# Attention scores over 128 lanes with grouped columns, a six-slot weight ring, and an earlier load of the next stage's weights

## The chip, the cores and the metric

One core of a Trainium2 chip runs the whole program in one launch. The metric is the device time of a run in microseconds. The engines are called PE (TensorE), ACT (ScalarE), DVE (VectorE), POOL (GpSimd) and SP (SyncE, which here only issues DMAs).

## The reference

A batch of B = 1024 rows passes an encoder pair, a small attention, an interference step and a top network. The changed part is the attention, over N = 4 tokens of D = 512 features, with H = 8 heads of HD = 64, and complex inputs sr and si:

```python
qr = heads(sr @ Wq_r.T + bq_r); qi = heads(si @ Wq_i.T + bq_i)
kr = heads(sr @ Wk_r.T + bk_r); ki = heads(si @ Wk_i.T + bk_i)
vr = heads(sr @ Wv_r.T + bv_r); vi = heads(si @ Wv_i.T + bv_i)
ar = einsum('bhnd,bhmd->bhnm', qr, kr) + einsum('bhnd,bhmd->bhnm', qi, ki)
ai = einsum('bhnd,bhmd->bhnm', qi, kr) - einsum('bhnd,bhmd->bhnm', qr, ki)
w = softmax(sqrt(ar ** 2 + ai ** 2 + 1e-08) * HD ** (-0.5), axis=-1)
out_r = einsum('bhnm,bhmd->bhnd', w, vr); out_i = einsum('bhnm,bhmd->bhnd', w, vi)
attn_r = out_r @ Wo_r.T + bo_r; attn_i = out_i @ Wo_i.T + bo_i
```

Every product is made of three: each operand is split into a high part (fp32r) and a low rest, and hi·hi, hi·lo and lo·hi are added up in PSUM (mm3, lines 41 to 43).

## The kernel before, in words

The program has five stages one behind the other, each a block of its own with a written-out order for every engine: two encoder layers (`encoder_first_layer`, `encoder_second_layer`), `attention`, `interaction_products` and `interference_and_top`. Between them data go through scratch tensors in HBM: `sT` (the encoder's output) into attention, `oT` out of it, `RI` out of `interaction_products`.

`attention` works in NBLK = 16 blocks of BLK = 64 batch rows. All 8 PSUM banks serve each of its phases in turn, so that each phase waits until the one before has emptied the banks. PE's order (lines 854 to 866) is:

```python
            projections(0, True)
            values(0)
            with pe.Fori(0, NBLK - 1) as i:
                scores(i)
                projections(i + 1, False)
                sums(i, True)
                values(i + 1)
```

- `projections(b)`: Q and K of both parts, feature-major (features on lanes, 4 tokens x 64 rows as 256 columns): 8 banks j of 2 x 4 x 3 products. ACT adds the bias and writes the high parts (`projections_hi`, line 878), DVE the low parts (`projections_lo`, line 927). For the imaginary keys DVE also writes a negated copy (line 935, `neg_done`).
- `values(b)`: V with batch rows on lanes, 4 banks of 4 x 3 products with 512 columns; ACT copies them out (`values_copy`, line 887).
- `scores(i)` (line 837): head by head; a head's 64 features lie on one half of the lanes, real and imaginary parts in tiles of their own. For each pair of heads, group g of 32 batch rows (the columns of parity g, read with a stride of 2) and n (real q, imaginary q), 64-lane products run alternately on the upper and lower half. A block has 4 x 2 x 2 x 3 x 2 = 96.
- DVE picks the matching batch rows out of the 128x512 score banks (`pick_scores`, lines 944 and 952), and together with ACT does the softmax and `spread_weights` (lines 986 and 990).
- `sums(i)` (line 852): attention-weighted values, 4 banks. A bank's lane halves hold real and imaginary parts, and the tile `o` wants them crossed for odd heads, so ACT (`sums_hi`, line 895) and DVE (`sums_lo`, line 1000) take two 64-lane instructions for each bank.

SP's order in the block loop is `load_s(i + 1)`, `store_o(i)`. `load_s(b)` (line 754) waits for `val_done` of the block before, since the four tiles `s` have one buffer; it issues four DMAs of 512 KB: s_rhi, s_rlo, s_ihi, s_ilo. The first two gate the real projections. `store_o(i)` (line 761) waits for `sum_lo` and issues two DMAs of 1 MB.

`WeightSplit` loads weights piece by piece into raw slots, ACT writes hi (line 641) and DVE lo (line 645). The 12 pieces of attention go through 4 slots in the tile `ri`; a later piece waits until its slot is used. The next stage's 5 pieces (`d_split`: bv, then four of Wo) use the same tile: four are loaded at attention's end, the fifth in `interaction_products`. That stage then loads `oT` (`load_o`, line 1089) and the interaction weights (`load_w`, line 1080, tile wi_raw); DVE's `mix_weights(0)` (lines 1240 and 1243) stands ahead of the bias sum (line 1296), on which PE's first large product waits.

## Time and profile before

| what | value |
|---|---|
| median of 3 runs | 3326.98 us (3326.91 to 3331.83) |
| the profiled execution | 3325.58 us, span 3324.0 us, mean granted clock 0.971 |
| PE busy | 3136.4 us, 94% of the span, 16400 matmuls |
| DVE busy | 1474.2 us, 44% |
| ACT busy | 995.8 us, 30% |
| attention, from its first matmul to its last sum | about 1560 to 2368 us |

The span runs from the first to the last instruction; the rest of the profiled execution lies around it. Busy shares are averages over all five stages. The idle time shown in brackets is that ahead of the first instruction of a line, with what ended it.

### The profile page before, as it was taken

What the parts mean: (1) busy time and instruction counts of PE and PEld (TensorE: products, weight loads), DVE (VectorE), ACT (ScalarE), POOL (GpSimd) and SP (SyncE); (2) the same over time, 40 slices, a digit from 0 to 9 for tenths busy, and PEclk for the clock granted to TensorE, in tenths of its full rate; (3) what the DMA queues carried; (4) which work ended last, traced back from release to release, by engine and by line L of the source; (5) the groups of instructions that cost most, each with busy time, mean ns of one, the idle gap of its engine ahead of it and who ended that gap; (6) DMA issues with size and microseconds to landing.
All of it is one profiled execution on the core that took longest, in us unless ns stands there. A gap on an engine that the chain in (4) does not pass through costs nothing. (4 is left out here: it accounts for less than half of the span.)

```text
span 3324.0 us, 42334 instructions
## 1 busy us (share of the span) xinstructions
PE 3136.4 (94%) x16400; PEld 2631.1 (79%) x16400; DVE 1474.2 (44%) x2390; ACT 995.8 (30%) x1606; POOL 209.6 (6%) x275
## 2 busy tenths in 40 slices
PE   9999999998999999997999999999699999678886
PEld 7888888886888888886999999999688888346565
DVE  3222222223521152123666666656434433688882
ACT  3111111113511163123333333333232322444432
POOL 4000000000101130110000000000000000000000
PEclk9999999999999999998999999999699999889998
DMA  5222222233523373346212221221443332311000
GB/s 169 79 76 76 76 79 76 76 102 105 177 73 102 98 207 107 98 121 186 78 73 79 101 78 74 101 92 60 152 145 134 124 129 82 111 70 57 34 30 7
DMA packets 138970, 323.12 MB, mean 97 GB/s; under 512 B 22784, under 2 KB 55568, under 8 KB 132752
## 3 DMA queue, kind: packets, MB, share of 16 engines
q1 hardware_dynamic: 114032, 240.23, 21.7%
q0 software_dynamic: 24864, 81.89, 8.3%
q8 instruction: 47, 0.77, 0.1%
q14 instruction: 27, 0.22, 0.0%
HBM read 219.31 MB, written 102.76 MB: 97 GB/s over the span
## 5 line engine op out<-in xcount | busy, mean ns | idle before, releaser
L41 PE MATMUL psum<-w_hi,x_hi 128*128 128x512 f32 x1152 | 449.2, 390 | 7.6 <-DVE w_lo L205 7.6
L42 PE MATMUL psum<-w_lo,x_hi 128*128 128x512 f32 x1152 | 449.1, 390 | 0.0
L43 PE MATMUL psum<-w_hi,x_lo 128*128 128x512 f32 x1152 | 449.0, 390 | 0.0
L41 PE MATMUL psum<-h_hi,w_hi 128*128 128x512 f32 x1024 | 400.7, 391 | 3.5 <-DVE s_lo L502 3.2
L43 PE MATMUL psum<-h_hi,w_lo 128*128 128x512 f32 x1024 | 399.1, 390 | 0.0
L42 PE MATMUL psum<-h_lo,w_hi 128*128 128x512 f32 x1024 | 399.0, 390 | 0.0
L205 DVE TENSOR_TENSOR w_lo<-w_raw,w_hi 128x512 fp32r<-128x512 f32 x144 | 99.0, 692 | 559.9 <-ACT w_hi L171 559.7
L475 DVE TENSOR_TENSOR w_lo<-w_raw,w_hi 128x512 fp32r<-128x512 f32 x176 | 121.5, 691 | 441.5 <-ACT w_hi L417 440.8
L171 ACT ACTIVATE w_hi<-w_raw 128x512 fp32r<-128x512 f32 x144 | 90.8, 631 | 603.4 <-PE psum L43 603.4
L41 PEld LDWEIGHTS psum<-w_hi,x_hi 128*128 128x128 f32 x1152 | 216.8, 188 | 52.8 <-DVE x_lo L220 7.6
L42 PEld LDWEIGHTS psum<-w_lo,x_hi 128*128 128x128 f32 x1152 | 216.8, 188 | 45.1
L43 PEld LDWEIGHTS psum<-w_hi,x_lo 128*128 128x128 f32 x1152 | 216.8, 188 | 45.0
L417 ACT ACTIVATE w_hi<-w_raw 128x512 fp32r<-128x512 f32 x176 | 110.8, 630 | 466.3 <-PE psum L43 456.2
L41 PEld LDWEIGHTS psum<-h_hi,w_hi 128*128 128x128 f32 x1024 | 192.7, 188 | 44.1 <-issue 3.6
L43 PEld LDWEIGHTS psum<-h_hi,w_lo 128*128 128x128 f32 x1024 | 192.7, 188 | 40.4
L42 PEld LDWEIGHTS psum<-h_lo,w_hi 128*128 128x128 f32 x1024 | 192.7, 188 | 39.5
L944 DVE TENSOR_TENSOR picked<-psum,mask 128x512 f32<-128x512 f32 x128 | 87.0, 690 | 177.0 <-PE psum L837 168.7
L41 PE MATMUL psum<-s_rhi,wc_hi 128*128 128x256 f32 x512 | 147.6, 288 | 17.4 <-DMA s_rlo<-sT_scratch 17.4
L41 PE MATMUL psum<-wi_hi,attn_hi 128*128 128x512 f32 x384 | 149.5, 389 | 0.0
L43 PE MATMUL psum<-wi_hi,attn_lo 128*128 128x512 f32 x384 | 149.5, 389 | 0.0
L42 PE MATMUL psum<-wi_lo,attn_hi 128*128 128x512 f32 x384 | 149.4, 389 | 0.0
L43 PE MATMUL psum<-s_rhi,wc_lo 128*128 128x256 f32 x512 | 145.9, 285 | 0.0
(239 smaller groups left out, 6163.9 us busy)
## 6 DMA issues: line engine op xcount, KB each, us to landing
w_raw<-in_w SPq DMA_DIRECT2D x320, 256.0 KB, 2.7
y_scratch<-y_rows POOLq DMA_DIRECT2D x64, 256.0 KB, 2.3
z<-y_scratch POOLq DMA_DIRECT2D x16, 1024.0 KB, 6.1
oT_scratch<-o_hi SPq DMA_DIRECT2D x16, 1024.0 KB, 3.9
oT_scratch<-o_lo SPq DMA_DIRECT2D x16, 1024.0 KB, 5.9
oT_hi<-oT_scratch SPq DMA_DIRECT2D x16, 1024.0 KB, 10.3
oT_lo<-oT_scratch SPq DMA_DIRECT2D x16, 1024.0 KB, 11.7
ri_in<-RI_scratch SPq DMA_DIRECT2D x8, 2048.0 KB, 7.8
```

What stands on the lines that cost most here:

```text
L41: pe.matmul(out, a_hi, b_hi, start=start, stop=False)
L42: pe.matmul(out, a_hi, b_lo, start=False, stop=False)
L43: return pe.matmul(out, a_lo, b_hi, start=False, stop=stop)
L171: act.activation(w_hi[:, k % RING, :], w_raw[:, k % RING, :], ACT.Copy).then_inc(w_hi_done, 1)
L205: dve.tensor_tensor(w_lo[:, k % RING, :], w_raw[:, k % RING, :], w_hi[:, k % RING, :].bitcast(F32), ALU.subtract).then_inc(w_lo_done, 1)
L417: act.activation(w_hi[:, k % RING, :], w_raw[:, k % RING, :], ACT.Copy).then_inc(w_hi_done, 1)
L475: dve.tensor_tensor(w_lo[:, k % RING, :], w_raw[:, k % RING, :], w_hi[:, k % RING, :].bitcast(F32), ALU.subtract).then_inc(w_lo_done, 1)
L944: dve.tensor_tensor(picked[:, j % 2, :, :], bank[:, j, :].rearrange("p (m b) -> p m b", b=NV), mask[:, :].unsqueeze(1).broadcast_to((P, 16 ...
```

## The change

The scores' operands are laid out anew. A head's real and imaginary features now share the 128 lanes of one column set (`q`, and `k` with c = 0), so that a score is one product of 128 lanes in place of two of 64. The weights and biases of the imaginary Q and K are permuted on the host (`crossed`), so that each projection's lane half already lies where it is wanted. The second set of keys (`k` with c = 1: minus the imaginary keys and the real ones, on the exchanged halves) is written by ACT (`turned_keys`), from the other lane half. It takes the place of DVE's negation. Columns are sorted by group when they are written (`by_group` reads PSUM with a stride of 2), so that PE reads them in a row. A block's scores are 8 x 2 x 3 = 48 products.

- Each projection bank is evacuated in four 64-lane instructions (side x d) instead of two of 128 lanes, on ACT and on DVE.
- `oT` and `o` keep the parts in the order in which a bank has them; `sum_piece` needs one 128-lane instruction per bank on each engine. `load_o` exchanges the halves instead: eight DMAs of 64 lanes for four of 128.
- The weight ring has six slots (four in the space of `o`, two in `wt`).
- The d_split slots: bv in a tile of its own, four of Wo in the space of `s`, all loaded after the last block's values. `ri` moves into the later stage.
- One semaphore counts the constants' loads of all stages.

```diff
-def sum_pieces(psum, o, j):
+def by_group(x):
+
+
+    return x.rearrange("p (n b g) -> p g n b", n=N, g=2)
+
+
+def sum_piece(psum, o, j):
 
 
 
     g, odd = j // 2, j % 2
-    for half in range(2):
-        lanes = slice(half * HD, (half + 1) * HD)
-        src = psum[lanes, j, :].rearrange("p (d n q) -> p d n q", n=N, q=32)
-        yield o[lanes, :, half ^ odd, :, g:BLK:2].rearrange("p n d q -> p d n q"), src
+    src = psum[:, j, :].rearrange("p (d n q) -> p d n q", n=N, q=32)
+    return o[:, odd, :, :, g:BLK:2].rearrange("p n d q -> p d n q"), src
+
+
+def head_halves(x, m, dt):
+
+
+
+    cross = m // 2
+    for side in range(2):
+        lanes = slice(side * HD, (side + 1) * HD)
+        yield lanes, x[lanes, 2 * dt + (side ^ cross)]
...
-        w_hi = sb("wc_hi", [P, 6, DT, 512], F32R)
-        w_lo = sb("wc_lo", [P, 6, DT, 512], F32R)
-        split = WeightSplit(chip, "c_w", [t["ri"][:, i, :, :].rearrange("p c f -> p (c f)") for i in range(4)], [
-            (t["wqkv"][m, :, kt:kt + 2, :].rearrange("p k f -> p (k f)"), 1024)
-            for m in range(6) for kt in (0, 2)])
...
-        s = [[sb(f"s_{e}{part}", [P, DT, N, BLK], F32R) for part in ("hi", "lo")] for e in "ri"]
-
-
-        q_r = [sb(f"q_r_{part}", [P, DT, N, BLK], F32R) for part in ("hi", "lo")]
-        q_i = [sb(f"q_i_{part}", [P, DT, N, BLK], F32R) for part in ("hi", "lo")]
-        k3 = [sb(f"k3_{part}", [P, DT, 3, N, BLK], F32R) for part in ("hi", "lo")]
-
-
-        v = sb("v", [P, G, DT, 4, HD])
-        wt = sb("wt", [P, 2 * G, DT, N * NV])
-        o = [sb(f"o_{part}", [P, N, 2, DT, BLK], F32R) for part in ("hi", "lo")]
...
+        w_hi = sb("wc_hi", [P, 6, DT, 512], F32R)
+        w_lo = sb("wc_lo", [P, 6, DT, 512], F32R)
+        v = sb("v", [P, G, DT, 4, HD])
+        wt = sb("wt", [P, 2 * G, DT, N * NV])
+        with nc.sbuf_tensor("wc_raw", [P, 4, 1024], F32) as wc_raw:
+            slots = [wc_raw[:, a, :] for a in range(4)]
+        o = [sb(f"o_{part}", [P, 2, N, DT, BLK], F32R) for part in ("hi", "lo")]
+        slots += [wt[:, 2 * a:2 * a + 2].rearrange("p j d q -> p (j d q)") for a in range(2)]
+        split = WeightSplit(chip, "c_w", slots, [
+            (t["wqkv"][m, :, kt:kt + 2, :].rearrange("p k f -> p (k f)"), 1024)
+            for m in range(6) for kt in (0, 2)])
+        split.into([(w_hi[:, m, kt:kt + 2, :].rearrange("p k f -> p (k f)"),
+                     w_lo[:, m, kt:kt + 2, :].rearrange("p k f -> p (k f)")) for m in range(6) for kt in (0, 2)])
+
+        s = [[t["s_tiles"][2 * e + part][:, :].rearrange("p (d n q) -> p d n q", d=DT, n=N)
+              for part in range(2)] for e in range(2)]
+
+
+        q = [sb(f"q_{part}", [P, H, G, N, 32], F32R) for part in ("hi", "lo")]
+        k = [sb(f"k_{part}", [P, 2, H, G, N, 32], F32R) for part in ("hi", "lo")]
+
+
         def dest(x, m, dt):
 
-            return (q_r[x][:, dt], k3[x][:, dt, 1], q_i[x][:, dt], k3[x][:, dt, 0])[m].rearrange("p n q -> p (n q)")
-
-        consts_loaded = chip.sem("c_consts_loaded")
+            return list(head_halves(k[x][:, 0] if m % 2 else q[x], m, dt))
...
             def store_o(i):
                 sp.wait_ge(sum_lo, 4 + 4 * (i + 1))
                 for part in range(2):
-                    sp.dma_start(t["oT"][part, i].rearrange("p n e d q -> p (n e d q)"),
-                                 o[part][:, :, :, :, :].rearrange("p n e d q -> p (n e d q)").bitcast(F32))\
+                    sp.dma_start(t["oT"][part, i].rearrange("p a n d q -> p (a n d q)"),
+                                 o[part][:, :, :, :, :].rearrange("p a n d q -> p (a n d q)").bitcast(F32))\
...
             with sp.Fori(0, NBLK - 1) as i:
                 load_s(i + 1)
                 store_o(i)
-            sp.wait_ge(split.lo_done, 12)
-            for j in range(4):
+            t["d_split"].load(sp, 0)
+            sp.wait_ge(val_done, 4 * NBLK)
+            for j in range(1, 5):
                 t["d_split"].load(sp, j)
             store_o(NBLK - 1)
...
             def scores(i):
 
 
-                pe.wait_ge(neg_done, 4 * (i + 1))
+                pe.wait_ge(turned_done, 8 * (i + 1))
                 for jj in range(4):
                     g, dtp = jj // 2, jj % 2
-                    for j in (2 * jj, 2 * jj + 1):
+                    for odd in range(2):
+                        j = 2 * jj + odd
                         if j < 4:
                             pe.wait_ge(sum_lo, 4 * i + j + 1)
                         else:
                             pe.wait_ge(val_copied, 4 * i + j - 4 + 1)
-                    for d in range(2):
-                        dt = 2 * dtp + d
-                        for n, (q, first) in enumerate(((q_r, 1), (q_i, 0))):
-                            for x, y in ((0, 0), (0, 1), (1, 0)):
-                                for odd in range(2):
-                                    lanes = slice(odd * HD, (odd + 1) * HD)
-                                    ks = k3[y][lanes, dt, first:first + 2].rearrange("p c n q -> p c (n q)")[:, :, g::2]
-                                    mm = pe.matmul(bank[:, 2 * jj + odd, 256 * d:256 * d + 256],
-                                                   group(q[x][lanes, dt], g), ks,
-                                                   start=(n, x, y) == (0, 0, 0), stop=(n, x) == (1, 1))
-                                    if (d, n, x) == (1, 1, 1):
-                                        mm.then_inc(score_done, 1)
+                        for d in range(2):
+                            h = 2 * (2 * dtp + d) + odd
+                            qs = [q[x][:, h, g].rearrange("p n b -> p (n b)") for x in range(2)]
+                            ks = [k[x][:, :, h, g].rearrange("p c n b -> p c (n b)") for x in range(2)]
+                            mm = mm3(pe, bank[:, j, 256 * d:256 * d + 256], qs[0], qs[1], ks[0], ks[1], True, True)
+                        mm.then_inc(score_done, 1)
...
-                    for d in range(2):
-                        dt = 2 * pair + d
-                        a = act.activation(dest(0, m, dt), bank[:, j, d * 256:(d + 1) * 256], ACT.Identity,
-                                           bias=bqk[:, m, dt:dt + 1])
+                    for side in range(2):
+                        for d in range(2):
+                            dt = 2 * pair + d
+                            lanes, dst = dest(0, m, dt)[side]
+                            a = act.activation(dst, by_group(bank[lanes, j, d * 256:(d + 1) * 256]), ACT.Identity,
+                                               bias=bqk[lanes, m, dt:dt + 1])
                     a.then_inc(proj_hi, 1)
+
+            def turned_keys(b):
+
+                for x, done in ((0, proj_hi), (1, proj_lo)):
+                    for pair in range(2):
+                        act.wait_ge(done, 8 * b + 7 + pair)
+                        for side, sign in ((0, -1.0), (1, 1.0)):
+                            lanes, other = (slice(y * HD, (y + 1) * HD) for y in (side, 1 - side))
+                            act.activation(k[x][lanes, 1, 4 * pair:4 * pair + 4].rearrange("p h g n b -> p (h g n b)"),
+                                           k[x][other, 0, 4 * pair:4 * pair + 4]
+                                           .rearrange("p h g n b -> p (h g n b)").bitcast(F32),
+                                           ACT.Copy, scale=sign).then_inc(turned_done, 1)
...
@@ -891,9 +918,8 @@
                 act.wait_ge(o_stored, 32 * (i + 1))
                 for j in range(4):
                     act.wait_ge(sum_done, 4 * i + j + 1)
-                    for dst, src in sum_pieces(bank, o[0], j):
-                        a = act.activation(dst, src, ACT.Copy)
-                    a.then_inc(sum_hi, 1)
+                    dst, src = sum_piece(bank, o[0], j)
+                    act.activation(dst, src, ACT.Copy).then_inc(sum_hi, 1)
...
             for j in range(12):
                 split.hi(act, j)
-            act.wait_ge(consts_loaded, 16)
+            act.wait_ge(consts_loaded, 48)
             projections_hi(0)
+            turned_keys(0)
             values_copy(0)
             with act.Fori(0, NBLK - 1) as i:
                 softmax(i)
                 projections_hi(i + 1)
+                turned_keys(i + 1)
                 sums_hi(i)
                 values_copy(i + 1)
...
-                    for d in range(2):
-                        dt = 2 * pair + d
-                        a = dve.scalar_tensor_tensor(out=dest(1, m, dt), in0=bank[:, j, d * 256:(d + 1) * 256],
-                                                     scalar=bqk[:, m, dt:dt + 1], in1=dest(0, m, dt).bitcast(F32),
-                                                     op0=ALU.add, op1=ALU.subtract)
+                    for side in range(2):
+                        for d in range(2):
+                            dt = 2 * pair + d
+                            (lanes, hi), (_, lo) = dest(0, m, dt)[side], dest(1, m, dt)[side]
+                            a = dve.scalar_tensor_tensor(out=lo, in0=by_group(bank[lanes, j, d * 256:(d + 1) * 256]),
+                                                         scalar=bqk[lanes, m, dt:dt + 1], in1=hi.bitcast(F32),
+                                                         op0=ALU.add, op1=ALU.subtract)
                     a.then_inc(proj_lo, 1)
-                    if m == 3:
-                        dve.wait_ge(proj_lo, 8 * b + j + 1)
-                        for x in range(2):
-                            k_i, k_n = (k3[x][:, 2 * pair:2 * pair + 2, c].rearrange("p d n q -> p d (n q)") for c in (0, 2))
-                            dve.tensor_scalar(k_n, k_i.bitcast(F32), -1.0, None, ALU.mult).then_inc(neg_done, 1)
...
-                    for (lo, src), (hi, _) in zip(sum_pieces(bank, o[1], j), sum_pieces(bank, o[0], j)):
-                        a = dve.tensor_tensor(lo, src, hi.bitcast(F32), ALU.subtract)
-                    a.then_inc(sum_lo, 1)
+                    (lo, src), (hi, _) = sum_piece(bank, o[1], j), sum_piece(bank, o[0], j)
+                    dve.tensor_tensor(lo, src, hi.bitcast(F32), ALU.subtract).then_inc(sum_lo, 1)
...
+        ri = sb("ri", [P, 4, 2, 512])
         wo = [sb(f"wo_{part}", [P, 2, DT, 512], F32R) for part in ("hi", "lo")]
         bv = [sb(f"bv_{part}", [P, 2, DT, 2], F32R) for part in ("hi", "lo")]
-        ri = t["ri"]
...
@@ -1086,11 +1110,12 @@
                     sp.wait_ge(attn_done, 8 * u)
                 for e in range(2):
                     for part in range(2):
-                        sp.dma_start(o[part][:, e, :, :, :].rearrange("p b d q -> p b (d q)").bitcast(F32),
-                                     t["oT"][part, half * 8:half * 8 + 8, :, n, e].rearrange("b p d q -> p b (d q)"))\
-                            .then_inc(o_loaded[e], 16)
-
-            split.load(sp, 4)
+                        for side in range(2):
+                            lanes = slice(side * HD, (side + 1) * HD)
+                            sp.dma_start(o[part][lanes, e, :, :, :].rearrange("p b d q -> p b (d q)").bitcast(F32),
+                                         t["oT"][part, half * 8:half * 8 + 8, lanes, e ^ side, n]
+                                         .rearrange("b p d q -> p b (d q)")).then_inc(o_loaded[e], 16)
+
             sp.wait_ge(t["o_stored"], 32 * (NBLK // 2 + 1))
             load_o(0, 0, True)
             load_w(0)
...
-                        pe.wait_ge(o_loaded[e], 32 * (u + 1))
...
+        t["consts_loaded"] = chip.sem("consts_loaded")
...
-        t["oT"] = chip.scratch("oT_scratch", (2, NBLK, P, N, 2, DT, BLK))
+        t["oT"] = chip.scratch("oT_scratch", (2, NBLK, P, 2, N, DT, BLK))
...
-        with nc.sbuf_tensor("ri", [P, 4, 2, 512], F32) as ri:
-            t["ri"] = ri
+        with ExitStack() as mem:
+            bv_raw = mem.enter_context(nc.sbuf_tensor("bv_raw", [P, 16], F32))
+            with nc.sbuf_tensor("wo_raw", [P, 4, 1024], F32) as wo_raw:
+                pass
+            s_mem = mem.enter_context(ExitStack())
+            s_tiles = [s_mem.enter_context(nc.sbuf_tensor(f"s_{e}{part}", [P, DT * N * BLK], F32R))
+                       for e in "ri" for part in ("hi", "lo")]
+            t["s_tiles"] = s_tiles
             t["d_split"] = WeightSplit(
-                chip, "d_wo", [ri[:, i, :, :].rearrange("p c f -> p (c f)") for i in range(4)],
+                chip, "d_wo", [bv_raw[:, :]] + [wo_raw[:, i, :] for i in range(4)],
                 [(d["bv"].rearrange("p e d c -> p (e d c)"), 16)] +
                 [(d["wo"][e, :, kt:kt + 2, :].rearrange("p k f -> p (k f)"), 1024)
                  for e in range(2) for kt in (0, 2)])
             attention(nc, chip, t)
+            s_mem.close()
...
     def crossed(w):
         return w.reshape(4, 2, 64, -1)[:, ::-1].reshape(w.shape)
+
+    flips = dict(q_r=False, k_r=False, q_i=True, k_i=True, v_r=False, v_i=False)
+    d["wqkv"] = np.stack([rows((crossed(L["W" + m]) if flips[m] else L["W" + m]).T) for m in names])
+    d["bqk"] = np.stack([column(crossed(L["b" + m]) if flips[m] else L["b" + m]) for m in names[:4]], 1)
```

## Rows read from the trace of the kernel before

**Rows 1.** Page: its first line.

```profile
span 3324.0 us, 42334 instructions
```

**Rows 2.** Windows: busy us (x instructions), clock, DMA share, GB/s; attention blocks, its tail.

```profile
core 0: us, PE busy (x) PEld busy (x) DVE busy (x) ACT busy (x) POOL busy (x), PEclk, DMA share, GB/s
...
1598.50:2345.00 746.50, 746.50 (x5591) 697.36 (x5592) 464.48 (x1072) 257.35 (x482) 0.00 (x0) 1.00 0.23 87
...
2372.00:2386.00 14.00, 12.82 (x60) 12.82 (x61) 3.49 (x3) 1.69 (x2) 0.00 (x0) 0.50 1.04 327
```

**Rows 3.** Timeline of PE, one block: start, us, what, shape, xcount.

```profile
1943.15 0.49 PE L837 MATMUL psum<-k_hi,q_r_hi 64*128 64x256 f32 x2
1943.46 0.41 PE L837 MATMUL psum<-k_lo,q_r_hi 64*128 64x256 f32 x2
...
1954.38 0.39 PE L41 MATMUL psum<-s_rhi,wc_hi 128*128 128x256 f32 x1
...
1977.52 3.74 PE L852 MATMUL psum<-wt,v 128*128 128x128 f32 x32
1981.01 0.48 PE L41 MATMUL psum<-wc_hi,s_rhi 128*128 128x512 f32 x1
...
1992.38 0.49 PE L837 MATMUL psum<-k_hi,q_r_hi 64*128 64x256 f32 x2
```

**Rows 4.** Timeline of PE: two products of only 2 columns, at clock 0.50.

```profile
2374.27 0.35 PE L43 MATMUL psum<-bv_hi,wo_lo 128*128 128x2 f32 x1
2374.48 0.35 PE L41 MATMUL psum<-bv_hi,wo_hi 128*128 128x2 f32 x1
```

**Rows 5.** Timeline of ACT, the same block.

```profile
1960.13 1.55 ACT L878 ACTIVATE q_r_hi<-psum,bqk 128x256 fp32r<-128x256 f32 x4
...
1978.61 5.17 ACT L895 ACTIVATE o_hi<-psum 64x512 fp32r<-64x512 f32 x8
```

**Rows 6.** Timeline of DVE, the same block.

```profile
1946.21 1.29 DVE L944 TENSOR_TENSOR picked<-psum,mask 128x512 f32<-128x512 f32 x2 [9.60 <-PE psum L837]
...
1964.08 2.50 DVE L990 TENSOR_TENSOR wt<-wgt_t,mask 128x512 f32<-128x512 f32 x4
1966.49 1.65 DVE L927 SCALAR_TENSOR_TENSOR q_r_lo<-psum,bqk,q_r_hi 128x256 fp32r<-128x256 f32 x4
...
1980.18 5.66 DVE L1000 TENSOR_TENSOR o_lo<-psum,o_hi 64x512 fp32r<-64x512 f32 x8
```

**Rows 7.** Timeline of SP's DMA issues, the same block.

```profile
1986.00 0.36 SPq L761 DMA_DIRECT2D oT_scratch<-o_hi  x1
1986.54 0.35 SPq L761 DMA_DIRECT2D oT_scratch<-o_lo  x1
1992.62 0.35 SPq L754 DMA_DIRECT2D s_rhi<-sT_scratch  x1
```

**Rows 8.** Timeline of SP's DMA issues: attention's last store.

```profile
2368.33 0.35 SPq L761 DMA_DIRECT2D oT_scratch<-o_hi  x1
```

**Rows 9.** DMA, eight blocks: issues, KB each, median us to landing.

```profile
oT_scratch<-o_hi SPq DMA_DIRECT2D x8, 1024.0 KB, 3.9
oT_scratch<-o_lo SPq DMA_DIRECT2D x8, 1024.0 KB, 5.9
s_rhi<-sT_scratch SPq DMA_DIRECT2D x8, 512.0 KB, 3.6
s_rlo<-sT_scratch SPq DMA_DIRECT2D x8, 512.0 KB, 4.3
```

**Rows 10.** Timeline of PE, first block: start of the values.

```profile
1587.23 0.48 PE L41 MATMUL psum<-wc_hi,s_rhi 128*128 128x512 f32 x1 [1.19 <-DVE q_i_lo L927]
```

**Rows 11.** Timeline of ACT, start of the stage behind attention.

```profile
2369.70 2.93 ACT L641 ACTIVATE wo_hi<-ri 128x1024 fp32r<-128x1024 f32 x3
2378.15 1.06 ACT L641 ACTIVATE wo_hi<-ri 128x1024 fp32r<-128x1024 f32 x1 [5.52 <-DMA ri<-in_wo]
```

**Rows 12.** Timeline of DVE, the same start.

```profile
2396.68 2.29 DVE L1240 TENSOR_TENSOR wi_raw<-wi_raw 128x2048 f32<-128x2048 f32 x1 [16.22 <-DMA wi_raw<-in_wint]
```

More of the change, by code:

```diff
@@ L1008, in _ @@
             dve.wait_ge(mask_done, 1)
-            dve.wait_ge(consts_loaded, 16)
+            dve.wait_ge(consts_loaded, 48)
             projections_lo(0)
@@ L1292, in _ @@
             dve.sem_inc(r_done, 4)
-            dve.wait_ge(consts_loaded, 16)
+            dve.wait_ge(consts_loaded, 64)
             mix_weights(0)
```

20 lines of the change are left out of this document (9 added, 11 removed).

## The prediction

 So a block costs what PE needs, unless something new comes on top. The timeline of PE splits one block, from the first score of block i at 1943.15 to that of the next at 1992.38: 49.23 us [rows 3]. Scores take 1954.38 - 1943.15 = 11.23, projections 23.14 (192 products, 0.1205 each), sums 3.49, values 11.37. The timelines of ACT and DVE show where these stand in that block [rows 5, 6], those of SP when a store and the next load are issued [rows 7], the DMA view how long they take [rows 9]. The last groups are the first block's start and the next stage's.
>
> **Scores on PE.** Before, the two half-lane products of a pair start together (one row, x2) and a pair takes 1943.46 to the next such step, 0.23 us by the 48 pairs in 11.23 us [rows 3]. A 128-lane product of the same 256 columns takes 0.1205 in the projections. What makes a pair cost two? A product of only 2 columns at half clock (1.2 GHz) still takes 0.21 us [rows 2, 4], which is 0.105 at full clock: that is the stationary operand's load, and a pair has two of them (2 x 0.115 = 0.23). After, 48 products each have one load and 256 columns in a row, as the projections do: 48 x 0.1205 + 0.1 = 5.88. PE gains 5.35 a block, and its own cycle becomes 43.88. Bounds: 0.23 a product (no gain) to 0.105 (6.1 gained); I take the projections' row, the same shape.
>
> The Trainium skill (TensorE: Matmul & The Clock Gate, Why this matters for your kernels) says that small products on distinct row groups run concurrently and that one of few rows takes as long as one of 128. By it alone the pair already costs one product, and packing would gain nothing on PE; by the rows it gains 5.35 a block. The trace agrees that the pair starts together, but its pitch is double.
>
> **ACT.** Each projection bank gets four evictions of 64 lanes and 256 columns for two. Lanes do not set the price in the rows (64x512: 5.17 / 8 = 0.65), so I take four as the row of four, 1.55 us [rows 5]. That is under PE's 2.89 a bank. The reading of PSUM with a stride of 2 is not in the trace: nothing added is one bound; the other is that each column costs double, +0.2 us an instruction (256 columns more, from 0.47 of 256 and 0.65 of 512). I take nothing, nearest to the strided writes of o_hi, which cost no more than their columns. New are eight copies of 64x1024 across lane halves: pitch (2.93 - 1.06) / 2 = 0.935 [rows 11], 7.5 us a block. Bounds: 0.65, the price of 512 columns, and 1.87, two passes. `sums_hi` falls from 5.17 to 2.6. All fits in ACT's idle time, but not its order: sums_hi stands behind the copies, which stand behind the last projection.
>
> **DVE.** From its first pick at 1946.21 to the end of wt at 1966.58 are 20.4 us [rows 6]; the first bank is now ready 1.0 after the scores' start (6 products + 0.3), not 3.06. wt ends at 21.4, then 8 x 1.57 for the low parts (four in 1.65): 33.9 after the scores' start. ACT wants the last of them only at about 36, so this lies beside it, with 2 us of cover. The negation goes, sums_lo halves (5.66 to 2.8).
>
> **The load of s: where a new wait comes.** It waits for val_done and may be hidden only by the scores. Before: s_rhi issued at 1992.62, s_rlo 0.53 later, landing in 4.3 [rows 7, 9], so 5.1 after the scores' start of 1992.38, with 11.23 of cover. Alone it would just fit in 5.88. But the store of o is issued at 1986.00 and has landed at 1986.54 + 5.9 = 1992.44, before the load starts [rows 7, 9]. That gap closes. I follow the chain from the projections' start:
>
> - projections 23.14, their last end 0.16, ACT's eviction of the last bank 1.55: 24.85
> - eight copies: 7.5; four sums_hi at 0.65: 2.6; the last sums_lo: 0.7; issue of the store 0.16 (1985.84 to 1986.00 before): 35.8
> - store landed 0.54 + 5.9 = 6.44 later; behind it 1 MB of s at 1.26 us for 0.5 MB (stores 2.54 per MB, loads 0.53 + 4.3 - 3.6 = 1.23 per half): 8.95
> - hand-overs between engines, some 0.3: 45.1 in all, and then the next projections start.
>
> This cycle is longer than PE's 43.88, so it sets the block: 49.23 - 45.1 = 4.1 saved, in 14 blocks. The first has no store ahead and saves 5.35. Sum: 57.4 + 5.35 = 62.8. Bounds of the last term: fully overlapped (PE's 43.88 rules), or as at attention's end, where 0.5 MB of Wo behind the store is used 2378.15 - 2368.33 = 9.8 us after the store's issue [rows 8, 11]; with another 0.5 MB 11.1, a cycle of 47.2. I take 8.95, as both of its rates are rows of these same transfers.
>
> **Ends of the stage.** Six slots bring the weights earlier, but the first block's values wait only 1.19 us [rows 10] and DVE's doubled evictions stand ahead of them: 0.5 gained (0 to 1.2). The last block has no products to follow, so its chain gains the earlier first bank, 2.06, and the last bank's halved eviction on ACT and DVE, 0.65 + 0.7: 3.4. In the next stage DVE waits 16.2 us for wi_raw [rows 12], the last transfer of a full DMA stretch (327 GB/s [rows 2]). Wo's fifth piece leaves it: -1.3. But the 4.2 MB of oT now come by half-lane DMAs, for which there is no row: at the old rate nothing is lost, at half of it 4.2 MB / 327 GB/s = 12.8 us. I take a third of that, +4.0, since DMAs of both halves stand in the queue together. In later rounds each load has the 33 us of 144 products (at 11.37 / 48 each) to hide behind. The semaphore merges cost nothing: all constants are loaded long before.
>
> The Trainium skill (SBUF — State Buffer, Door 1: The DMA port swizzle) says that lanes 0 to 63 reach 8 of the 16 ports, so a half-lane DMA has half the fabric's rate. By its 435 GB/s I estimate 218, thus 19.3 us for 4.2 MB and +6.5 in place of +4.0. No row here shows it.
>
> **Sum.** 62.8 + 0.5 + 3.4 + 1.3 - 4.0 = 64.0. The profiled execution is 3325.6 us (span 3324.0), hence 3261.6; the median of the runs shown is 1.4 above that execution: **3263 us**.
>
> **Rivals.**
>
> 1. *PE stays the bound* (store and load overlap, or the copies are cheap). 15 x 5.35 = 80.3 in place of 62.8: 3245. For: the chain is only 1.2 us longer than PE's cycle. Against: the transfers share 16 engines that showed no slack. 0.20.
> 2. *Strided evictions or a slower queue.* With +0.2 on DVE's 32 instructions the low parts end at 40.3, the copies at 42.2, the store is issued at 45.7 and the cycle grows by 1 to 2 us: 3284. With the 11.1 us of the last store, 14 x 2.1 lost: 3292. 0.18.
> 3. *No gain on PE*: the pair costs 0.23 by its columns, not by its loads, and so does the packed product. The load stays hidden; only the ends count: 3326. Against it are the 2-column rows and the projections. 0.04.
> 4. *Slower: the crosswise copies.* If moving between lane halves costs ACT two passes, 1.87 us each, the chain grows by 7.5 to 52.6; 14 x 3.4 = 47 lost, 5.4 + 0.5 + 3.4 + 1.3 - 4.0 = 6.6 gained: 3368. It decides from 0.935 + 4.1 / 8 = 1.45 us a copy. For: no row has such a copy. Against: 64-lane and 128-lane evictions cost the same. 0.06.
>
> My forecast (3252 to 3276 by itself) has 0.52. The range, 3240 to 3298, takes in rivals 1 and 2 and leaves out the 0.10 of rivals 3 and 4 and about as much for the tails of the others. A change of 0.2% (6.7 us) is about what a measurement of this kernel tells from none. The forecast and rivals 1 and 2 make faster 0.90; rival 3 lies within the bound for 0.03, and its rest with rival 4 makes slower 0.07.
>
> **What the profile after would show.** L41 to L43 with 128x256 for the scores, at a pitch of 0.12; a block period of 45.1; PE idle about 1.2 us at each projections' start, released by the DMA of s_rlo; store and load issued within 3 us of each other; a landing of s_rlo above 6 us; copies of 64x1024 at 0.94. If the idle time before the projections is absent, rival 1 holds; if the copies show over 1.45, rival 4; if the evictions of 64x256 take over 0.6, rival 2. At the next stage's start wi_raw should land some 31 us after the last store's issue (2396.68 - 2368.33 = 28.4 before). I would be wrong most of all if ACT were late for a cause that I do not see, since each microsecond in that chain counts 14 times.

## The result, and the profile after

The changed kernel takes 3298.38 us (median of 4 runs, 3295.66 to 3301.11), against 3326.94 before: a ratio of 0.9914, interval 0.9900 to 0.9929. It is 28.6 us faster, where 64 were forecast. The profiled execution took 3301.11 us with a span of 3299.6, 24.4 less than that of before. It is the slowest of the four, so sums within the trace are made against 24.4.

The windows of the kernel after answer to [rows 2]: the attention blocks, then from one block its scores, the gap behind them and the first 3.4 us of the projections, and the transfers ahead of the next stage. Columns as in [rows 2].

```profile
core 0: us, PE busy (x) PEld busy (x) DVE busy (x) ACT busy (x) POOL busy (x), PEclk, DMA share, GB/s
1598.50:2324.00 725.50, 671.64 (x4856) 640.44 (x4854) 516.66 (x1205) 439.71 (x789) 0.00 (x0) 0.97 0.24 90
```

```profile
1749.30:1752.00 2.70, 2.70 (x23) 2.70 (x24) 2.56 (x6) 0.00 (x0) 0.00 (x0) 1.00 0.62 255
...
1929.50:1935.30 5.80, 5.80 (x49) 5.71 (x48) 4.54 (x7) 1.88 (x2) 0.00 (x0) 1.00 1.01 359
1935.30:1938.70 3.40, 0.15 (x2) 0.00 (x0) 3.16 (x5) 0.00 (x0) 0.00 (x0) 1.00 1.00 405
1938.70:1942.10 3.40, 3.34 (x15) 3.35 (x16) 3.09 (x7) 0.11 (x1) 0.00 (x0) 0.52 0.50 205
```

```profile
2341.00:2351.00 10.00, 8.43 (x40) 8.43 (x40) 3.79 (x4) 1.96 (x3) 0.00 (x0) 0.50 1.05 248
2351.00:2361.00 10.00, 10.00 (x49) 10.00 (x48) 0.00 (x0) 0.00 (x0) 0.00 (x0) 0.50 1.11 220
2361.00:2371.00 10.00, 2.21 (x11) 2.12 (x10) 1.96 (x1) 0.00 (x0) 0.00 (x0) 0.50 0.76 254
```

In this stretch PE is now idle for 54 of 725.5 us, and its clock is at 0.97 on the mean. 47 of the 54 are fourteen gaps of 3.3 us, one in each block but the first; the other 7 stand behind the last block's scores, which the stretch of [rows 2] did not take in.
The timeline of PE in that block, from one block's first score to the next's, answers to [rows 3]:

```profile
1929.54 0.28 PE L41 MATMUL psum<-k_hi,q_hi 128*128 128x256 f32 x1
...
1929.89 0.28 PE L41 MATMUL psum<-k_hi,q_hi 128*128 128x256 f32 x1
...
1938.76 0.56 PE L41 MATMUL psum<-s_rhi,wc_hi 128*128 128x256 f32 x1 [3.31 <-DMA s_rlo<-sT_scratch]
1939.12 0.42 PE L42 MATMUL psum<-s_rlo,wc_hi 128*128 128x256 f32 x1
```

```profile
1962.25 3.73 PE L865 MATMUL psum<-wt,v 128*128 128x128 f32 x32
1965.74 0.48 PE L41 MATMUL psum<-wc_hi,s_rhi 128*128 128x512 f32 x1
...
1977.02 0.28 PE L41 MATMUL psum<-k_hi,q_hi 128*128 128x256 f32 x1
```

Scores are 48 products at a pitch (the time from one product's start to the next) of 0.12 us and fit in 5.8, as forecast. Behind them stands a gap of 3.3 us that ends with the landing of s_rlo. ACT, DVE and SP in the same block answer to [rows 5 to 7]:

```profile
1962.45 1.67 ACT L893 ACTIVATE k_hi<-psum,bqk 64x256 fp32r<-64x256 f32 x4 [1.05 <-PE psum L43]
1964.15 4.30 ACT L904 ACTIVATE k_hi<-k_hi 64x1024 fp32r<-64x1024 f32 x4
1968.47 4.31 ACT L904 ACTIVATE k_lo<-k_lo 64x1024 fp32r<-64x1024 f32 x4
1972.81 2.18 ACT L922 ACTIVATE o_hi<-psum 128x512 fp32r<-128x512 f32 x4
```

```profile
1973.48 2.48 DVE L1025 TENSOR_TENSOR o_lo<-psum,o_hi 128x512 fp32r<-128x512 f32 x4 [7.54 <-ACT o_hi L922]
```

```profile
1928.63 0.36 SPq L778 DMA_DIRECT2D oT_scratch<-o_hi  x1
1929.17 0.35 SPq L778 DMA_DIRECT2D oT_scratch<-o_lo  x1
1930.04 0.61 SPq L771 DMA_DIRECT2D s_rhi<-sT_scratch  x1
1930.83 1.12 SPq L771 DMA_DIRECT2D s_rlo<-sT_scratch  x1
...
1976.12 0.35 SPq L778 DMA_DIRECT2D oT_scratch<-o_hi  x1
```

The eight copies run from 1964.15 to 1972.78, back to back; only then come the sums, the store (1976.12) and the load. The DMA view of seven blocks answers to [rows 9]: o_lo and above all both halves of s take longer to land than before (5.9, 3.6, 4.3).

```profile
oT_scratch<-o_lo SPq DMA_DIRECT2D x7, 1024.0 KB, 6.9
s_rhi<-sT_scratch SPq DMA_DIRECT2D x7, 512.0 KB, 7.3
s_rlo<-sT_scratch SPq DMA_DIRECT2D x7, 512.0 KB, 7.8
```

In the first block PE waits twice, where [rows 10] has one wait of 1.19 us:

```profile
1568.79 0.39 PE L41 MATMUL psum<-s_rhi,wc_hi 128*128 128x256 f32 x1 [1.44 <-DVE wc_lo L645]
...
1588.87 0.48 PE L41 MATMUL psum<-wc_hi,s_rhi 128*128 128x512 f32 x1 [3.48 <-DVE q_lo L957]
```

At the start of the next stage, the last store, DVE and PE answer to [rows 8, 12]:

```profile
2337.48 0.35 SPq L778 DMA_DIRECT2D oT_scratch<-o_hi  x1
```

```profile
2369.04 2.29 DVE L1265 TENSOR_TENSOR wi_raw<-wi_raw 128x2048 f32<-128x2048 f32 x1 [24.25 <-DMA wi_raw<-in_wint]
```

```profile
2374.11 0.79 PE L41 MATMUL psum<-oT_hi,wo_hi 128*128 128x512 f32 x1 [10.90 <-DVE bo L1321]
```

**Where the 24.4 us came from.** By the first score of each block: the first block starts 1.7 us later (1598.60 before, 1600.26 after); it then takes 42.8 us instead of 49.2 (no store stands ahead of its load), -6.4; the other 14 take 47.71 on the mean instead of 49.22, -21.2; from the last block's first score to the last store 26.5 us instead of 31.4, -4.9; from there to the next stage's first large product 36.6 instead of 33.5, +3.1; the two last stages +3.3, at a slightly lower clock. Sum: -24.4.

### The profile page after: what moved, and what is told of

It is laid out like the page before. It is cut to its first block and busy times, and to the rows that moved or that the text cites. A ratio compares the mean times of both kernels' runs of the same rounds, so it can differ in the third digit from the quotient of the medians.

```text
span 3299.6 us, 41308 instructions
## 1 busy us (share of the span) xinstructions
PE 3058.1 (93%) x15632; PEld 2574.2 (78%) x15632; DVE 1522.9 (46%) x2518; ACT 1187.0 (36%) x1926; POOL 209.1 (6%) x275
## 5 line engine op out<-in xcount | busy, mean ns | idle before, releaser
L41 PE MATMUL psum<-s_rhi,wc_hi 128*128 128x256 f32 x512 | 155.0, 303 | 65.7 <-DMA s_rlo<-sT_scratch 50.7
L41 PEld LDWEIGHTS psum<-s_rhi,wc_hi 128*128 128x128 f32 x512 | 107.5, 210 | 69.3 <-issue 39.1
L42 PE MATMUL psum<-s_rlo,wc_hi 128*128 128x256 f32 x512 | 152.6, 298 | 0.0
```

The lines of the kernel that those rows point to most:

```text
L41: pe.matmul(out, a_hi, b_hi, start=start, stop=False)
L42: pe.matmul(out, a_hi, b_lo, start=False, stop=False)
```

## The experiments

**The cycle through ACT and the store.** A block's length is set by a chain that closes on itself: projections, ACT's evictions and copies, sums, the store, the load behind it, and then the next projections. It can be opened at ACT (first run) or at the load (second). Ratios to the kernel before stand in brackets.

```diff
 # ACT, in the block loop
-                turned_keys(i + 1)
                 sums_hi(i)
+                turned_keys(i + 1)
```

> ACT copies the sums out ahead of the crosswise key copies; nothing else differs from the changed kernel. Theory A (the block is a cycle through ACT: projections, eviction, eight copies at 1.08, sums_hi, sums_lo, store, load behind the store): the store is issued about 28.6 us after the projections' start instead of 37.4, has landed before the load of s is issued, and the load is hidden by the scores. The idle time of 3.3 us before the projections goes, the block falls from 47.5 to about 44.0, and the time from 3298 to about 3249. Theory B (s has one buffer and its load of 5 us is by itself too long for scores of 5.9 us, whatever the store does): the idle time stays at 2 to 3.3 us and the time at 3285 to 3300. Theory C (the granted clock falls after each gap and that is where the gain went): without the gap as A, with it as B.

Measured 3231.04 us (0.9714, 0.9698 to 0.9731).

```diff
 # SP
-                        sp.wait_ge(val_done, 4 * b)
+                        sp.wait_ge(val_done, 4 * b - 2 + 2 * e)
...
-            with sp.Fori(0, NBLK - 1) as i:
-                load_s(i + 1)
-                store_o(i)
+            load_s(1)
+            with sp.Fori(0, NBLK - 2) as i:
+                load_s(i + 2, (0,))
+                store_o(i)
+                load_s(i + 2, (1,))
+            store_o(NBLK - 2)
```

> s_rhi and s_rlo are loaded as soon as the first two value banks are done (the last readers of these tiles), ahead of the store in SP's order; ACT's order stays. Theory A: the load leaves the cycle, 5.7 us earlier and in front of the store; the block is PE's own, about 44.0, and the time about 3249, the same as with the sums first. Theory B: as the load no longer needs the scores' cover, also about 3249, so this run alone does not tell A from B, but with the other it does. If ACT's chain is too long for another reason (the copies gate the scores), the block stays above 46 and the time above 3275.

Measured 3224.25 us (0.9694, 0.9678 to 0.971). Theory A holds in both and B falls: with the buffer and the load as they were, putting the sums first removes the gap. The timeline of SP in the first shows the store now 5.0 us ahead of the load instead of 1.4, so that little of it is left when the load begins. In six of the 15 blocks the projections still start 0.1 to 0.5 us late, and in five of these six they then take 22.7 us instead of 21.8:

```profile
1938.24 0.35 SPq L778 DMA_DIRECT2D oT_scratch<-o_hi  x1
...
1943.22 0.35 SPq L771 DMA_DIRECT2D s_rhi<-sT_scratch  x1
```

Both are faster than their 3249, because PE's own cycle is shorter than I had it. With the early load each of the last 14 blocks takes 42.30 us: scores 5.75, projections 21.78, sums 3.49, values 11.28. Its timeline of PE, the first product of a block's projections and of its sums:

```profile
1945.60 0.29 PE L41 MATMUL psum<-s_rhi,wc_hi 128*128 128x256 f32 x1
```

```profile
1967.38 0.83 PE L868 MATMUL psum<-wt,v 128*128 128x128 f32 x6
```

The changed kernel's projections, behind a gap, take 22.7 to 24.8 us, 23.70 on the mean: 1.9 a block, 27 us in all, is lost behind the gap, not in it. Where the clock rows show the lower level, a product takes 0.21 us for the first 2.6 to 6 us (3.4 in most blocks); where they show 1.00, in one block, the pitch is 0.118 instead of 0.113 for all 192 products.

**The store's share of the load.**

```diff
 # SP, store_o: a quarter of o_lo
+                    n = (2048, 512)[part]
-                    sp.dma_start(t["oT"][part, i].rearrange("p a n d q -> p (a n d q)"),
-                                 o[part][:, :, :, :, :].rearrange("p a n d q -> p (a n d q)").bitcast(F32))\
+                    sp.dma_start(t["oT"][part, i].rearrange("p a n d q -> p (a n d q)")[:, 0:n],
+                                 o[part][:, :, :, :, :].rearrange("p a n d q -> p (a n d q)")[:, 0:n].bitcast(F32))\
```

> The second store of each block writes a quarter of o_lo, and the next stage reads the high part in place of the low one, so the low parts of the attention's output are left out. Theory A with transfers served in the order of issue: 0.75 MB less stands ahead of the load, at 2.5 us per MB 1.9 us; s_rlo lands 1.9 us earlier after the store's issue, and as the cycle runs through it, the block falls from 47.5 to 45.6 and the time by 14 x 1.9 = 27 us, to about 3271. Theory B: no effect of the store, 47.5 and 3298.

Measured 3263.88 us (one run), 34.5 below the changed kernel. From the store's issue to the projections' start are 8.65 us instead of 10.13, so 1.5 of the expected 1.9 came off there. The store's share of the load's wait is shown by this. The gap shrank to 1.8 us in the block below and 2.0 on the mean, and projections of 21.9 us in 8 of the 14 blocks gave the rest.

```profile
1911.57 0.35 SPq L779 DMA_DIRECT2D oT_scratch<-o_hi  x1
```

```profile
1920.22 0.38 PE L41 MATMUL psum<-s_rhi,wc_hi 128*128 128x256 f32 x1 [1.83 <-DMA s_rlo<-sT_scratch]
```

**The price of a copy.**

```diff
-                                           k[x][other, 0, 4 * pair:4 * pair + 4]
+                                           k[x][lanes, 0, 4 * pair:4 * pair + 4]
```

> The key copies read the lane half they write, not the other; the second set of keys is not exchanged. If crossing the halves is what costs ACT 1.08 us a copy instead of the 0.94 pitch of 128-lane copies of the same 1024 columns, the eight copies fall from 8.6 to 7.5 us and the block from 47.5 to 46.4, 15 us in all, to about 3283. If the price comes from the 64-lane form or from alternating between the halves, nothing changes: 47.5 and 3298.

Measured 3296.58 us (one run): nothing changes. The timeline of ACT has the same 4.30 us for four copies as the kernel after, so crossing the lane halves is free. What is left is the 64-lane form itself or the change of lanes between neighbours; these were not told apart.

```profile
1962.87 4.30 ACT L904 ACTIVATE k_hi<-k_hi 64x1024 fp32r<-64x1024 f32 x4
```

**Why a pair of score products had cost 0.23 us.** Two kernels from the one before: the columns of both operands (q, which is loaded as the stationary one, and k, which moves past it) in a row, and pairs taken apart.

```diff
-                                    ks = k3[y][lanes, dt, first:first + 2].rearrange("p c n q -> p c (n q)")[:, :, g::2]
+                                    ks = k3[y][lanes, dt, first:first + 2].rearrange("p c n q -> p c (n q)")[:, :, g * 128:g * 128 + 128]
...
-                                                   group(q[x][lanes, dt], g), ks,
+                                                   q[x][lanes, dt].rearrange("p n q -> p (n q)")[:, g * 128:g * 128 + 128], ks,
```

> The kernel before, its paired score products of 64 lanes kept, but reading 128 columns in a row in place of every second one (the groups of batch rows are mixed up, so the scores are others). Theory A (a pair costs two loads of the stationary operand): 0.23 us a pair as before, scores 11.2 us, 3327. Theory B (a pair runs side by side and the stride of 2 halves its rate): 0.12 a pair, scores 5.8, a block 43.9, and 3327 - 15 x 5.4 = 3246 if nothing else gets in the way.

Measured 3243.94 us (one run): theory B, not mine. Scores take 5.95 us with the same 96 products of 64 lanes, and with the same 96 loads.

```diff
+                    for odd in range(2):
-                    for d in range(2):
+                        for d in range(2):
...
-                                for odd in range(2):
```

> The kernel before, with the same 96 score products of 64 lanes, but first the 12 of one lane half and then the 12 of the other, so that none has a partner beside it. Theory A (the loads bound a pair): 0.115 to 0.12 a product, scores 11.2 to 11.5 us, 3325 to 3332. Theory B (a pair runs side by side, at half rate because of its columns): 0.23 a product, scores 22 us, about 3327 + 15 x 11 = 3490.

Measured 3447.62 us (one run). Within one lane half a product has a pitch of 0.23 us, twice what theory A allows; where the last products of one half meet the first of the other, they run side by side (the two rows at 1884.68), so scores take 17 us, not 22. Timeline of PE in that kernel:

```profile
1883.30 0.41 PE L837 MATMUL psum<-k_hi,q_r_lo 64*128 64x256 f32 x1
1883.53 0.40 PE L837 MATMUL psum<-k_hi,q_i_hi 64*128 64x256 f32 x1
...
1884.68 0.41 PE L837 MATMUL psum<-k_hi,q_r_lo 64*128 64x256 f32 x1
1884.68 0.48 PE L837 MATMUL psum<-k_hi,q_r_hi 64*128 64x256 f32 x1
```

The pitch of 0.23 us stays when the granted clock falls to 0.50 later in the same scores, as the windows and the timeline show. Products in a row go from 0.12 to 0.21 us at that level (the kernel after, from 1938.76). So the stride's price does not follow the clock; that it lies in the reading of the operand is a conclusion from this, not a measurement:

```profile
1882.80:1886.00 3.20, 3.20 (x19) 3.00 (x19) 0.19 (x1) 1.88 (x2) 0.00 (x0) 1.00 0.59 191
...
1892.00:1899.50 7.50, 7.50 (x44) 7.47 (x42) 4.83 (x8) 0.00 (x0) 0.00 (x0) 0.50 0.00 0
```

```profile
1892.61 0.41 PE L837 MATMUL psum<-k_hi,q_r_lo 64*128 64x256 f32 x1
...
1892.84 0.41 PE L837 MATMUL psum<-k_hi,q_i_hi 64*128 64x256 f32 x1
```

Taken together: lane halves run side by side, and at the higher clock a column stride of 2 doubles the time of a product. Both operands had the stride, and no run took it from one of them alone. The loads of the stationary operand in the kernel before (timeline of PEld, start of a block's scores) speak for the moving one: the second starts 0.12 us after the first, though both are strided, so a strided load need not take 0.23.

```profile
1943.15 0.19 PEld L837 LDWEIGHTS psum<-k_hi,q_r_hi 64*128 64x128 f32 x2 [0.36 <-issue]
1943.27 0.19 PEld L837 LDWEIGHTS psum<-k_lo,q_r_hi 64*128 64x128 f32 x2
```

**The grouped columns alone,** done in full:

```diff
-        q_r = [sb(f"q_r_{part}", [P, DT, N, BLK], F32R) for part in ("hi", "lo")]
+        q_r = [sb(f"q_r_{part}", [P, DT, G, N, 32], F32R) for part in ("hi", "lo")]
...
-                        a = act.activation(dest(0, m, dt), bank[:, j, d * 256:(d + 1) * 256], ACT.Identity,
+                        a = act.activation(dest(0, m, dt), by_group(bank[:, j, d * 256:(d + 1) * 256]), ACT.Identity,
...
-                                    ks = k3[y][lanes, dt, first:first + 2].rearrange("p c n q -> p c (n q)")[:, :, g::2]
+                                    ks = k3[y][lanes, dt, first:first + 2, g].rearrange("p c n b -> p c (n b)")
```

> The kernel before with one part of the change alone: the columns of Q and K are sorted by group when they are evacuated (PSUM read with a stride of 2, the 16 evictions of 128 lanes kept), and the paired 64-lane products read them in a row. No packing over 128 lanes, no crosswise copies, no new ring. The theory left by the run with columns in a row (the stride of 2 was the whole price of the scores): scores 5.95 us, a block 43.94, no gap, 3244. Rival (the strided reading of PSUM costs ACT or DVE its price again): evictions of 128x256 over 0.47 us, the store late, a gap ahead of the projections, above 3260.

Measured 3244.25 us (0.9757, 0.974 to 0.9773): 81 us faster than before, and 54 faster than the whole change. The timelines of PE and ACT:

```profile
1903.98 0.28 PE L841 MATMUL psum<-k_lo,q_r_hi 64*128 64x256 f32 x2
1904.10 0.28 PE L841 MATMUL psum<-k_hi,q_r_lo 64*128 64x256 f32 x2
```

```profile
1918.65 1.55 ACT L882 ACTIVATE q_r_hi<-psum,bqk 128x256 fp32r<-128x256 f32 x4
```

A pair now starts every 0.12 us, and four evictions of 128 lanes that read PSUM with a stride of 2 take 1.55 us, the very figure of [rows 5].

**The half-lane loads.**

```diff
-                        for side in range(2):
-                            lanes = slice(side * HD, (side + 1) * HD)
-                            sp.dma_start(o[part][lanes, e, :, :, :].rearrange("p b d q -> p b (d q)").bitcast(F32),
-                                         t["oT"][part, half * 8:half * 8 + 8, lanes, e ^ side, n]
+                        sp.dma_start(o[part][:, e, :, :, :].rearrange("p b d q -> p b (d q)").bitcast(F32),
+                                     t["oT"][part, half * 8:half * 8 + 8, :, e, n]
```

> The changed kernel, but oT is loaded by four DMAs of 128 lanes instead of eight of 64, without the exchange of the halves (which is left out). Theory A (half-lane DMAs reach half of the ports): in the stretch after the last store the rate returns from 220 to 254 GB/s to about 330, and the first large product of the next stage comes 4 to 5 us earlier after that store (36.6 us with the halves, 33.5 in the kernel before with one more piece of Wo): 3298 to about 3294. Theory B (only SP's extra issues cost): at most 1 us.

Measured 3290.34 us (0.9890, 0.9873 to 0.9906), 8.0 below the changed kernel. In its trace the first large product comes at 2364.81, 28.5 us after the last store at 2336.35, instead of 36.6, and the stretch of 10 us that had 220 GB/s now has 410. Theory A, and more than it expected.

```profile
2364.81 0.79 PE L41 MATMUL psum<-oT_hi,wo_hi 128*128 128x512 f32 x1 [2.50 <-DVE bo L1319]
```

```profile
2349.00:2359.00 10.00, 10.00 (x49) 10.00 (x48) 0.00 (x0) 0.00 (x0) 0.00 (x0) 0.50 1.06 410
```

28.5 us is also 5.0 less than the 33.5 of the kernel before, which has whole lanes too, but one more piece of Wo in this stretch.

**Why the projections became faster.** The same products have a pitch of 0.1200 us before, and 0.1133 after, in the first block already. Two runs come first: in one all tiles of attention are shifted by 64 bytes (the edit shown), in the other the tiles s are placed ahead of the weights.

```diff
+        sb("pad", [P, 16])
         w_hi = sb("wc_hi", [P, 6, DT, 512], F32R)
```

> The kernel before with an unused tile of 64 bytes per lane ahead of attention's tiles, which only shifts their addresses; the moving tile s comes to a multiple of 256 bytes, where it lies in the changed kernel, too. Before, the projections' products have a pitch of 0.1200 us, in the changed kernel the same products have 0.1133 where no gap stands ahead of them. Theory A (the place of the tiles in the memory sets it): pitch 0.1133, projections 21.8 instead of 23.1 us, a block 47.9, and 3327 - 20 = 3307. Theory B (it is a state that the 64-lane products ahead leave behind): 0.1200 and 3327.

Measured 3326.87 us (1.0001, 0.9991 to 1.0011).

> The kernel before with the tiles s placed ahead of the weights in the memory, as in the changed kernel, and nothing else. Theory A (the distance or order of the moving and the stationary tile sets the projections' pitch): 0.1133 instead of 0.1200, a block 47.9, 3307. Theory B (the place is not the cause): 0.1200, 3327.

Measured 3326.44 us (1.0001, 0.9991 to 1.0011). In both the projections stay at 23.13 us. Then unused bytes between the weights and s:

```diff
+        sb("pad", [P, 80])
         s = [[sb(f"s_{e}{part}", [P, DT, N, BLK], F32R) for part in ("hi", "lo")] for e in "ri"]
```

> The kernel before with an unused tile of 320 bytes per lane between the weights and s. In the slow cases so far the moving tile and the stationary one lie a multiple of 8192 bytes apart (98304 in the kernel before, 16384 with s first), in the fast one 22848. Theory A (such a distance makes the two reads of PE collide): pitch 0.1133, projections 21.8 us, a block 47.9, and 3326 - 20 = 3306. Theory B (something else of the changed kernel): 0.1200 and 3326.

Measured 3313.79 us (0.9963, 0.9949 to 0.9977), with projections of 21.87 us in 8 of the 15 blocks and 22.72 (a pitch of 0.118) in the other 7. Two rows of its timeline of PE, the first products of a block's projections and sums:

```profile
1751.68 0.38 PE L41 MATMUL psum<-s_rhi,wc_hi 128*128 128x256 f32 x1
```

```profile
1773.55 1.72 PE L853 MATMUL psum<-wt,v 128*128 128x128 f32 x14
```

> As the run with 320 bytes between the weights and s, but 64 bytes. If any distance off the multiple of 8192 does, 0.1133 and 3306; if the distance must be larger than that, 0.1200 and 3326.

Measured 3307.70 us (one run); projections 21.88 and 22.72 in turn. So where s lies relative to the weights, the two tiles that PE reads together, changes the pitch. With 98304 or 16384 bytes from the first tile of the one to the first of the other it was 0.1200 in every block; with 64 or 320 bytes added to the 98304, or at the 22848 of the changed kernel, it was 0.1133 or 0.118. No other distances were tried, and why these differ is not shown.

**Mended versions.** The changed kernel with both cures (sums first, early load), and with this in the next stage:

```diff
-            mix_weights(0)
             dve.wait_ge(bias_done, 1)
...
             dve.wait_ge(bias_ready, 1)
+            mix_weights(0)
```

> The changed kernel with the sums ahead of the key copies, the load of s_r ahead of the store, and in the next stage DVE's bias sum ahead of the mixing of the weights. The first two together cannot give more than PE's own cycle of 42.3, which the early load alone has reached (3224). The third: the first large product of the next stage waited 10.9 us for DVE, which was waiting for wi_raw; it can now start right behind the bias products: 10 us less, 3214. If the oT tiles are not there yet by then, half of it, 3219.

Measured 3214.50 us (0.9661, 0.9644 to 0.9677), the fastest of all. The timeline of PE: the first large product waits 0.63 us for DVE, not 10.9.

```profile
2291.46 0.79 PE L41 MATMUL psum<-oT_hi,wo_hi 128*128 128x512 f32 x1 [0.63 <-DVE bo L1323]
```

> The kernel before with grouped columns only (pairs kept), the tiles s first, the load of s_r ahead of the store, and the bias sum ahead of the mixing. Grouped columns give 3244, the bias sum 8 us of the wait of 8.0: 3236; if the place of s also brings the projections to 0.1133, another 20: 3216. A rival to the changed layout: if it comes within 10 us of the mended changed kernel without 128-lane packing, the packing itself is worth nothing here.

Measured 3237.23 us (0.9734, 0.9717 to 0.975). This is the kernel before with grouped columns, s first, the early load and the same edit of the next stage. s first leaves the projections at 23.13 here too. These 1.35 us a block, 0.2 in the scores (5.95 for 5.76) and 0.1 in the values make 24.6 in 15 blocks; the measured distance to the other one is 22.7. Grouped columns with bytes between weights and s were not tried.

> The mended changed kernel with the same 320 bytes between q and k, which lie 16384 bytes apart there. Theory A: the scores fall from 0.1200 to 0.1133 a product, 5.76 to 5.44 us a block, 5 us in all: 3214 to 3209. Theory B: no change.

Measured 3224.84 us (0.9689, 0.9673 to 0.9705), 10 slower than without the bytes. The scores fell only to 5.66 us, and the projections behind them took 22.61 instead of 21.78. Why a phase goes on at 0.118 or 0.113 depending on how it was entered stays open.

## Why the prediction was wrong

The direction was right, and so was what comes to bound a block: a gap behind the scores that ends with the DMA of s_rlo, in a cycle through ACT's copies and the store. The size was not: 28.6 us for 64. The step that failed is the length of that cycle, forecast as 45.1 us and measured as 47.7 (point 3). The reason given for PE's gain was wrong as well, though its number held (point 1).

1. **Scores on PE: the number held by luck, the reason did not.** 5.88 us forecast, 5.8 measured. I had laid the pair's 0.23 us to two loads of the stationary operand. Taking the stride away halves it with all 96 products and loads in place (3243.94 us), and unpaired products still have 0.23 each. The sentence of the Trainium skill that I had weighed against it (TensorE: Matmul & The Clock Gate, Why this matters for your kernels: small products on distinct row groups run concurrently) was the right one. The packing gives PE 0.2 us a block (5.75 for 5.95); grouping the columns gives the other 5.3. I had named the columns as the cause only together with "no gain", in rival 3, and had not seen that the change takes that cause away too.
2. **PE's own cycle** was put at 43.88 us and is 42.30: the projections run at 0.1133 where the tiles lie otherwise, and the values at 11.28. This gain was missed, and it is also why the two cures gave more than expected.
3. **The load behind the store**, the term of 45.1 us, is 47.71 on the mean. In the block shown (47.49) its parts are: projections 23.49 for 23.14; copies 8.63 for 7.5; from the copies' end to the store's issue 3.34 for 3.46; from there to the projections' start 10.13 for 8.95. The two mis-sized terms are the copies, 1.08 us each where I took the pitch of 128-lane ones, 0.935, and the queue. The load lands 7.8 us after its issue, behind a store of which I had taken the undisturbed landing; the row of attention's last store, 11.1 by my own reckoning, was the other end of that bound. In 14 blocks these two make 14 x 2.3 = 32 of the 36 us that the blocks fell short. The two runs that open the cycle, and the one with the smaller store, show that this is where the time went.
4. **The clock** was not in the sum, that is, put at nothing without a reason. A gap of 3.3 us is followed in most blocks by 3 us or more at the lower level. Against projections of 21.78 without a gap it costs 1.9 a block together with the slower pitch; it hides in point 3 because the faster projections of point 2 cancel most of it.
5. **The first block** starts 1.7 us later, not 0.5 earlier. PE waits for weights (1.44 us, where it had no such wait) and for DVE's doubled evictions (3.48 instead of 1.19).
6. **Attention's tail**: 4.9 us gained for 3.4.
7. **The next stage's start**: 3.1 us lost for 2.7, and this match is luck. Half-lane loads cost 8.1 where I had 4.0; all else there, the fifth piece of Wo among it, gave 5.0 where I had 1.3. The rate is 220 to 254 GB/s, 327 before. The Trainium skill (SBUF — State Buffer, Door 1: The DMA port swizzle) gives half of the ports to one lane half; the trace agrees, with 220 GB/s for half lanes and 410 for whole ones in like stretches. The time of the whole-lane run is 8.0 us lower, nearer to the 6.5 estimated from that page's figure than to my 4.0. (The 144 products behind which later loads hide are 34 us at 11.37 / 48 each, not 33; nothing hangs on it.)
8. **Rivals.** Rival 4 fell: lane crossing costs ACT nothing. Of rival 2, the slower queue came true and the strided reading of PSUM did not. The time of 3298 lies beyond that rival's far end of 3292 and is made up otherwise: 10.1 us instead of 11.1 from the store to the projections, and dearer copies, which that rival did not have.

## What to carry to other kernels

Look for a column stride in a product's operands before packing lanes: sorting columns in an eviction that has to be made anyway was free (1.55 us for four on ACT, as before), and alone gave 81 us, while packing brought copies, half-lane evictions and half-lane DMAs with it. When a phase that hides a transfer is shortened, follow the transfer's whole cycle, the store ahead of it in the queue included; then order the work so that nothing else stands in that cycle (67 to 74 us here, by moving one line, or by splitting one wait and issuing the load ahead of the store). A gap on PE can cost more than its length: here 3.3 us of gap were followed by projections 1.9 us longer on the mean, most of it at the lower clock.

## What the runs showed of the hardware

- fp32r products of 64 lanes and 256 columns, with both operands read at a column stride of 2, have a pitch of 0.23 us. In a row they have 0.12, as those of 128 lanes do. At the lower clock the strided ones keep 0.23, and products in a row take 0.21.
- Two 64-lane products on different lane halves run side by side: a pair in a row starts every 0.12 us.
- The distance between the moving and the stationary tile changed the pitch from 0.1200 us to 0.1133 or 0.118; 64 unused bytes between them were enough.
- The same gap of 3.3 us left the clock at 1.00 in one block and at 0.5 in the next.
- Four 64-lane evictions, two on each lane half, take 1.67 us, four of 128 lanes 1.55. Four 64x1024 copies take 4.30, whether or not they cross from one lane half to the other.
- 1 MB of load issued 1.4 us behind a 2 MB store was in use 10.1 us after the store's issue; with 0.75 MB less in the store, 8.65.
